# Second scan stage: two projection banks as one 1024-wide buffer

**Profile.** How to read it: one execution, slowest core, us unless ns; L and a number is a source line. 1 busy time by engine, 2 the same in 40 slices (tenths; PEclk the granted TensorE clock), 3 DMA queues, 4 the chain that set the end, 5 groups by cost and what they waited for, 6 DMA issues and landing times. The chain is left out here.

```text
span 4682.8 us, 40849 instructions
## 1 busy us (share of the span) xinstructions
PE 4121.8 (88%) x10016; PEld 1443.2 (31%) x10016; DVE 3772.8 (81%) x2998; ACT 2457.8 (52%) x2772; POOL 3502.6 (75%) x1079
## 2 busy tenths in 40 slices
PE   3899898998699999999999999999999999997888
PEld 1333333332233333333333333333333333332222
DVE  4888888886288888888888888888888888893555
ACT  2444444442455556555555555655555555544665
POOL 2888788885288888888988888888888888980000
PEclk8999999997599999999999999999999999997999
DMA  5555555554255655555555555555555555552222
GB/s 157 202 196 202 204 201 196 194 196 138 75 204 208 217 209 207 209 214 213 207 212 210 207 209 209 204 208 214 209 210 208 208 207 216 209 197 84 91 94 89
DMA packets 184767, 882.86 MB, mean 189 GB/s; under 512 B 24112, under 2 KB 32688, under 8 KB 118672
## 3 DMA queue, kind: packets, MB, share of 16 engines
q1 hardware_dynamic: 184720, 882.31, 52.4%
HBM read 845.87 MB, written 17.50 MB: 184 GB/s over the span
## 5 line engine op out<-in xcount | busy, mean ns | idle before, releaser
L595 POOL TENSOR_TENSOR prod<-hst,c_sb 128x2048 f32<-128x2048 f32 x512 | 2314.7, 4521 | 372.3 <-PE psum L987 238.0
L987 PE MATMUL psum<-prod,ident 128*128 128x512 f32 x4096 | 1985.0, 627 | 3.4 <-POOL prod L595 3.4
L1298 DVE TENSOR_TENSOR_SCAN hst<-dA,psum 128x1024 f32<-128x1024 f32 x576 | 1316.2, 2285 | 72.4 <-DVE psum L1277 49.0
L987 PEld LDWEIGHTS psum<-prod,ident 128*128 128x128 f32 x4096 | 784.3, 199 | 1183.4 <-issue 1103.5
L587 POOL TENSOR_TENSOR dbu<-dtu,dbu 128x1024 f32<-128x1024 f32 x448 | 1056.7, 2359 | 119.3 <-DVE dtu L1329 114.5
L1298 DVE TENSOR_TENSOR_SCAN hst<-psum,dbu 128x1024 f32<-128x1024 f32 x448 | 1019.2, 2275 | 13.6 <-POOL dbu L587 13.3
L1277 DVE TENSOR_TENSOR psum<-dtu,psum 128x1024 f32<-128x1024 f32 x576 | 701.6, 1218 | 230.9 <-PE psum L969 230.9
L1005 PE MATMUL psum<-xin,wpre 128*128 128x512 f32 (+1 forms) x960 | 521.0, 653 | 55.9 <-DMA wpre<-w_m 23.6
L699 ACT ACTIVATE psum<-dt,wpost 128x1024 f32<-128x1024 f32 x336 | 375.3, 1117 | 314.9 <-DVE hst L1298 314.0
L685 ACT ACTIVATE dA<-dt,wpost 128x1024 f32<-128x1024 f32 x432 | 491.2, 1137 | 8.5 <-ACT dt L788 8.4
L969 PE MATMUL psum<-rows,ident 32*128 32x512 f32 x1152 | 345.8, 678 | 149.2 <-DVE hst L1298 149.1
(11 more groups left out here) (159 smaller groups left out, 3341.3 us busy)
## 6 DMA issues: line engine op xcount, KB each, us to landing
c_sb<-bc_scratch SPq DMA_DIRECT2D x512, 1024.0 KB, 4.6
dbu<-bc_scratch SPq DMA_DIRECT2D x448, 512.0 KB, 5.4
gsp<-g_scratch SPq DMA_DIRECT2D x64, 512.0 KB, 3.7
xin<-xin SPq DMA_DIRECT2D x64, 255.8 KB, 5.2
wpre<-w_m SPq DMA_DIRECT2D x48, 322.0 KB, 4.9
wpre<-w_m SPq DMA_DIRECT2D x16, 386.0 KB, 5.0
wpost<-v_m SPq DMA_DIRECT2D x48, 104.0 KB, 4.4
bc_scratch<-rows SPq DMA_DIRECT2D x32, 128.0 KB, 2.5
```

Of the source, the lines that this page charges most:

```text
L595: nc.gpsimd.tensor_tensor(prod[RING_OF[q.par][k]][:], hst[RING_OF[q.par][k]][:], c_sb[k % 2][:], ALU.mult).then_inc(ph.prod, 1)
L987: i = nc.tensor.matmul(ypsum[:, h, :], ident[:], prod[RING_OF[q.par][k]][:, j, h * HL:(h + 1) * HL], start=False, stop=(k == NS // 2 - 1 a ...
L1298: nc.vector.tensor_tensor_scan(hst[RING_OF[q.par][s // 2]][:, s % 2, :], decay, term, 0.0, ALU.mult, ALU.add).then_inc(ph.scan, 1)
```

**Timings so far.**

- time, median of 3 runs: 4689.39 us
- time of the profiled execution / its span: 4684.63 us / 4682.8 us
- mean granted TensorE clock of the core: 0.938 of full speed
- 2000 to 2120 us, within the second scan stage: TensorE busy: 109.50 of 120 us
- VectorE busy: 106.51 of 120 us
- GpSimd busy: 106.60 of 120 us
- ScalarE busy: 71.58 of 120 us
- granted clock in that stretch: 0.97

**Reference program.**

```python
residual = hidden if residual is None else hidden + residual
hidden = rmsnorm(residual, norm_w[i])
# the mixer:
xz = x @ in_w
u, z = jnp.split(xz, 2, axis=-1)
uc = silu(conv4(u) + cb)                    # causal, 4 taps, one filter per channel
x_dbl = uc @ xp_w                           # dt_r, Bm, Cm
dt = softplus(dt_r @ dt_w + dt_b)
# per channel (128) and state (16), over the 1024 tokens:
h = exp(dt * A) * h + (dt * uc) * B
y = sum over the states of h * C, + uc * Dp
hidden = (y * silu(z)) @ out_w
```

**Change tried.** Banks 6 and 7 become one buffer `pp` of 1024 tokens. It is used five times an item, whole: scale, z, x, step size (dt), B and C; the step-size chain and the output projection use it too, in between. The z projection runs its two halves in different row tiles (partitions 0 to 63 and 64 to 127), which reads the shifted copy of the input that the convolution uses. The step-size chain is done whole, in five operations, where it was two chains of five halves. The norm's scale is done at the start of an item for the item two ahead. The output projection moves from slots 6 and 7 to slot 5, the residual from slots 7 and 8 to slot 5. The stage gets functions of its own (`scan_m1`) on ScalarE, TensorE and VectorE; SyncE and GpSimd keep theirs with other slots and counts.

```diff
-            xp = [sb(f"xin{p}", [P, 4 + L], to=st) for p in range(2)]
+            xp = [sb(f"xin{p}", [P, 8 + L], to=st) for p in range(2)]
+        pp = psum[:, 6:8, :]
+        pp_flat = pp.rearrange("p a b -> p (a b)")
-        m1 = Phase("m1", N_M1, 10, 2)
-        UPDATED_OF = {"m2": 4 * B, "m1": 2 * B}
+        m1 = Phase("m1", N_M1, 5, 1)
+        UPDATED_OF = {"m2": 4 * B, "m1": B}
 # SyncE: shift, one column more, and two slots earlier
-                sp.dma_start(xp[m.par][C:P, 5:4 + L], xp[m.par][0:C, 4:3 + L])
+                sp.dma_start(xp[m.par][C:P, 5:5 + L], xp[m.par][0:C, 4:4 + L])
-                        if k == (7 if m1_kind else 4) and left > 1:
+                        if k == (5 if m1_kind else 4) and left > 1:
 # GpSimd: the next block's scaled input after product 3, not 5
-                in_step = 5 if ph.kind == "m1" else 2
+                in_step = 3 if ph.kind == "m1" else 2
 # ScalarE, scan_m1
+                def z_out(m):
+                    act.wait_ge(ph.pre_mm, use_count(m, Z))
+                    wait(act, ph.dtu, m.n)
+                    nc.scalar.activation(raw[:, 1, :], pp_flat, ACT.Copy).then_inc(ph.pre_ev, 1)
...
+                def log_part(m):
+                    act.wait_ge(ph.ex, m.n + 1)
+                    act.wait_ge(ph.pre_ev, use_count(m, BC))
+                    nc.scalar.activation(pp_flat, expx, ACT.Square, bias=half_b).then_inc(ph.sqk, 1)
+                    nc.scalar.activation(logs, expx, ACT.Ln, bias=one_c).then_inc(ph.ln, 1)
+                def front(m, s):       # of item q + 1
+                    if s == 1:  z_out(m)
+                    if s == 3:  x_out(m)
+                    if s == 4:  silus(m)
+                    if s == 6:  dt_out(m)
+                    if s == 7:  exp_part(m); bc_out(m)
+                    if s == 9:  log_part(m)
+                    if s == 13: dt_copy(m)
+                        if s == 0 and left > 1:
+                            scale_out(q + 2)
+                        if s == 10 and left > 1:
+                            square_in(q + 3)
 # TensorE, scan_m1
+                def project_z(m):
...
+                    pe.wait_ge(ph.pre_ev, use_count(m, Z) - 1)
+                    for h in range(2):
+                        rows_h = HALF[h]
+                        i = nc.tensor.matmul(pp[:, h, :], w[rows_h, W_Z:W_Z + DI], x[rows_h, 4 + h + h * HL:4 + h + (h + 1) * HL],
+                                             start=True, stop=True)
+                def project_dt(m):
+                    o = ph.col["dt"]
+                    pe.wait_ge(ph.us, 2 * m.n + 1)
+                    pe.wait_ge(ph.pre_ev, use_count(m, DT) - 1)
+                    if not (m.k is None and m.c == 0):
+                        pe.wait_ge(ph.post_ev, up + m.n - 1)      # the residual has read pp
...
+                def project_bc(m):
+                    pe.wait_ge(ph.pre_ev, use_count(m, BC) - 1)   # Abs and Relu have read pp
...
+                def front(m, s):       # of item q + 1
+                    if s == 1:  project_z(m)
+                    if s == 2:  project_x(m)
+                    if s == 6:  project_dt(m)
+                    if s == 7:  project_bc(m)
+                        if s == 0 and left > 1:
+                            scale(q + 2)
+                        if s == 5:
+                            skip_term(q)
+                            if not first:
+                                project_out(q + -1, ...)
+                        if left > 0:
+                            front(q + 1, s)
+                        for item, k, h in sums.get(s, ()):        # as before
 # VectorE, scan_m1
+                early = {10: 1, 11: 3, 12: 4}
+                late = {9: 0, 10: 2}
+                    for s in range(NS):
+                        if s in BY_DVE:
+                            input_term(q, s)
+                        if left > 0 and s in early:
+                            step_size(q + 1, early[s])
+                        states(q, s)
+                        if not first and s == 4:
+                            gated(q + -1)
+                        if not first and s == 5:
+                            residual(q + -1)
+                        if left > 0 and s in late:
+                            step_size(q + 1, late[s])
```

More of the change, by code:

```diff
@@ L310, in __init__, with rows_ready, scale_count, use_count @@
                 self.late = 0 if kind == "m1" else 1
-            def rows_ready(self, eng, m):
+            def rows_ready(self, eng, m, use=None):
                 if self.kind == "m1":
-                    eng.wait_ge(self.pre_ev, self.pre_uses * m.n + self.bc_use + 2)
+                    eng.wait_ge(self.pre_ev, use_count(m, use))
                 else:
                     eng.wait_ge(self.hi, m.n + 1)
+        def scale_count(m):
+            return 1 if m.k is None and m.c == 0 else 5 * m.n - 3
+        def use_count(m, use):
+            return 5 * m.n + 2 + use
+        Z, X, DT, BC = range(1, 5)
         m2 = Phase("m2", N_M2, 8, 4)
-        m1 = Phase("m1", N_M1, 10, 2)
-        UPDATED_OF = {"m2": 4 * B, "m1": 2 * B}
+        m1 = Phase("m1", N_M1, 5, 1)
+        UPDATED_OF = {"m2": 4 * B, "m1": B}
         def g_par(s):
@@ L375, in load_pre @@
             def load_pre(ph, m):
-                wait(sp, ph.pre_ev, ph.pre_uses * ((m + -2).n + 1))
+                if ph.kind == "m2":
+                    wait(sp, ph.pre_ev, ph.pre_uses * ((m + -2).n + 1))
+                elif not (m.k is None and m.c < 2):
+                    sp.wait_ge(ph.pre_ev, use_count(m + -2, BC))
                 w = ph.col["width"]
@@ L388, in shift @@
                 sp.wait_ge(ph.xp, m.n + 1)
-                sp.dma_start(xp[m.par][C:P, 5:4 + L], xp[m.par][0:C, 4:3 + L]).then_inc((ph.shift0, ph.shift1)[m.par], 16)
+                sp.dma_start(xp[m.par][C:P, 5:5 + L], xp[m.par][0:C, 4:4 + L]).then_inc((ph.shift0, ph.shift1)[m.par], 16)
             def save_rows(ph, m):
-                ph.rows_ready(sp, m)
+                ph.rows_ready(sp, m, BC)
                 carry_wait(sp, passed)
@@ L584, in input_term @@
                     if j == 0:
-                        pool.wait_ge(ph.dtu, 2 * q.n + 2)
+                        pool.wait_ge(ph.dtu, q.n + 1 if ph.kind == "m1" else 2 * q.n + 2)
                     pool.wait_ge(ph.b_in[b], 16 * uses(DBU_OF, b, q.half, q.par, j))
@@ L597, in block_in @@
                 def block_in(m):
-                    wait(pool, ph.pre_mm, ph.pre_uses * ((m + -2).n + 1))
+                    if ph.kind == "m2":
+                        wait(pool, ph.pre_mm, ph.pre_uses * ((m + -2).n + 1))
+                    elif not (m.k is None and m.c < 2):
+                        pool.wait_ge(ph.pre_mm, use_count(m + -2, X))
                     dst = xp[m.par][0:C, 4:4 + L]
@@ L862, in scan_part, with scan_m1, decay_sb, decay_ps @@
                 over_scans(act, ph.items, body)
+            def scan_m1(ph):
+                act.preload_act_table_set(LN_EXP)
+                def decay_sb(q, s):
+                    i = BY_DVE.index(s)
+                    if i == 0:
+                        act.wait_ge(ph.dt, q.n + 1)
+                        act.wait_ge((ph.wpost0, ph.wpost1)[q.par], 16 * (q.half + 1))
+                    item, before = divmod(i - 3, ND)
+                    wait(act, ph.scan, NS * (q.n + item) + BY_DVE[before] + 1)
+                    nc.scalar.activation(dA[i % 3][:], dt[q.par][:], ACT.Exp,
+                                         scale=wpost[q.par][:, V_A + s:V_A + s + 1]).then_inc(ph.da_sb, 1)
+                def decay_ps(q, s):
+                    wait(act, ph.scan, NS * q.n + s - 1)
+                    nc.scalar.activation(bbc_flat[1], dt[q.par][:], ACT.Exp,
+                                         scale=wpost[q.par][:, V_A + s:V_A + s + 1]).then_inc(ph.da_ps, 1)
+                def square_in(m):
+                    act.wait_ge(ph.post_ev, m.n + 1)
+                    if not (m.k is None and m.c == 0):
+                        act.wait_ge(ph.pre_mm, scale_count(m + -1))
+                    nc.scalar.activation(square, R[:, bass.ds(m.image * L, L)], ACT.Square).then_inc(ph.sq, 1)
+                def scale_out(m):
+                    wait(act, ph.xp, m.n)
+                    act.wait_ge(ph.pre_mm, scale_count(m))
+                    nc.scalar.activation(rstd, pp_flat[0:C, :], ACT.Ln, bias=eps_c[0:C, :]).then_inc(ph.pre_ev, 1)
+                    act.wait_ge(ph.pre_ev, scale_count(m))
+                    nc.scalar.activation(rstd, rstd, ACT.Exp, scale=-0.5).then_inc(ph.rstd, 1)
+                def z_out(m):
+                    act.wait_ge(ph.pre_mm, use_count(m, Z))
+                    wait(act, ph.dtu, m.n)
+                    nc.scalar.activation(raw[:, 1, :], pp_flat, ACT.Copy).then_inc(ph.pre_ev, 1)
+                def x_out(m):
+                    act.wait_ge(ph.pre_mm, use_count(m, X))
+                    nc.scalar.activation(raw[:, 0, :], pp_flat, ACT.Identity,
```

(264 more changed lines are left out.)

**Effect.** Change in run time: +2.5%.

The changed kernel takes 4804.86 us (median; 4799.19 to 4808.77), the kernel before 4687.24 us beside it: the ratio is 1.0249, 95% interval 1.0231 to 1.0266. It is slower by 118 us, outside the predicted range and on the other side.

A forecast was written before the change was run, and what follows sets the result against it. VectorE was taken to set the pace in the second scan stage, with TensorE feeding it; terms of -1.3, -1.2, +0.5, +1.7 and -0.3 us, taken as -0.8 an item over 48 items, gave 38 us, so 4650 us, between 4605 and 4705.

The forecast's parts named there:

- the wait for ScalarE's Square: Before VectorE's first step-size operation, second half-chain: one bank serves both halves; with one chain the wait goes, -1.3 us an item.
- the wait of the input term of state 10: VectorE's 1.54 us wait at state 10: VectorE gets there later by itself, about 0.3 is left, -1.2 us an item.
- the wait of y: VectorE before the gate: from 1.73 to about 0.2 us; together with input term 4's longer wait, +0.5 us an item.
- a wait at the residual: After scan 5: skip term and output projection take 3.9 us against one scan of 2.2, so +1.7 us an item.
- the step-size operations and residuals, whole for halves: VectorE: ten operations of 0.68 us become five of 1.22, two residual halves one; by estimate, with overlap, -0.3 us.
- The input term of state 4: Second half of the x projection, 1.98 us, now ahead of state 4's spread: waits 2.0 more; with y's shorter wait, +0.5.
- The sum: Ledger of one item in the second scan stage: -0.6 to -0.9 us, say -0.8, over 48 items: 38 us.
- the chain of handovers on the shared buffer: Output projection to B/C projection one after the other; at 2 us an item more, about 4745 us; slower by over 0.2%: 0.24.
- a late spread of state 8: TensorE's spread of state 8 comes late as well if the shared buffer's handovers cost 2 us an item more than counted.

**Why the prediction was wrong.**

The forecast was 4650 us, a gain; the changed kernel took 4804.86, a loss of 118. The main cause is TensorE's clock. The change makes TensorE idle for 4.26 us in one piece in every item, ahead of the spread of state 14 (the matmul that copies the state's row of B over the partitions); the granted clock then falls to half, and in half of the items it falls again 17 us later, in the stretch where VectorE waits for TensorE. Items take 64.3 us on average, against 61.45 before. With zero-weight matmuls put into TensorE's idle time, so that the granted clock stays at 1.00, items take 60.7 us in the changed kernel and still 61.45 in the old one. So the change itself gained about 0.7 us an item, and the clock took 3.6. In whole times the two filled kernels take 4631.64 and 4683.87 us.

Point by point:

- That the wait for ScalarE's Square would go (1.3 us an item), that the wait of the input term of state 10 (VectorE's multiplication of the spread row) would shrink from 1.54 to 0.3 us, and the wait of y, the gate's multiplication, from 1.73 to 0.2: all held. They measured 0.0, 0.28 and 0.0 us.
- That a wait at the residual would come, 1.7 us, behind the skip term and the output projection: it came, with 1.97 us.
- That the step-size operations and residuals, whole for halves, would save 0.3 us: VectorE's busy time fell from 54.7 to 54.3 us an item.
- The step that failed: the waits for TensorE were worked out from matmul durations at full clock, and no term was put in for a slower one. The input term of state 4 was to wait 2.0 us more. Over the 44 items it waited 3.8 us on average for 0.7, up to 5.65. The input term of state 15, for which the sum has nothing, waited 2.6 us for 0.0, between 1.8 and 3.6. With TensorE's idle time filled the two wait 2.7 and 0.1 us: at full clock the 2.0 us were right. The difference, 3.6 us an item, is what the clock took.
- What made TensorE stand still: the step-size chain was packed between the scans of states 9 and 12, just where TensorE waits for VectorE, and the scale left slots 10 and 11. With the five step-size operations spread over slots 9 to 14 the idle time fell from 4.26 to about 2.3 us. That the scale, two pieces of 1.12 us before, makes up the rest is argued and was not tried.
- The sum: the terms as given add up to 0.6 us an item, and the 0.8 that was used has no term for the rest. With the clock held in both kernels the gain is 0.74 us, so the forecast gain was near what the change is worth at full clock. Of the 52 us between the two filled kernels about 33 come from the 44 items of the loop, and about 16 from the start of the stage, which the forecast didn't count.
- The sign of it was in the trace of before: 3.38 us of idle time in every item, and the sums behind it taking 5.00 us for 3.70. It cost nothing there. With three matmuls put into that idle time the old kernel took 4830.51 us, since the drop moved 8 us on, to a place where VectorE waits for TensorE.
- The way to the other side that the prediction named was the chain of handovers on the shared buffer, with a late spread of state 8 as its sign. It isn't the cause: the input term of state 8 waits 0.0 us in the changed kernel, the filled one has all the handovers and takes 4631.64 us, and with the step-size operations merely spread out, and no matmul added, the changed kernel took 4666.24 us, faster than the kernel before.

What stays open: why the clock falls in the spread of state 2 in some items and not in others. With four matmuls added at slot 12, TensorE does the same work there with 0.7 us of idle time in both, and some items have a drop and some have none. One more matmul ahead of that spread was enough to hold the clock in all of them.

**What to carry to other kernels.**

When a change moves work off a TensorE that is nearly full, look for the longest idle time that it leaves in one piece, and for what runs behind it; a drop of the clock cost nothing here where nobody waits for TensorE, and up to 6.6 us of a 60 us item where VectorE does. Spread the other engine's work so that TensorE's idle time comes in short pieces, or fill it with harmless matmuls, in every such place: in the kernel before, filling one alone moved the drop to a worse one and cost 142 us. Compare kernels by items at full clock first, and then ask what the clock does to each.

**What the runs showed of the hardware.**

The clock fell behind idle times of very different lengths: 4.26, 3.38, 1.94 and 1.92 us in one piece, and also with no more than 0.7 us just before it. The same idle time didn't always bring a drop: with the step-size operations spread out, 2.2 to 2.6 us of it brought one in 23 of 44 items and none in 21. Matmuls with zero weights held it: 1.00 over 2600 us. The Trainium skill ("TensorE: Matmul & The Clock Gate", HAM oscillation) describes a loop that pays the return to full clock once in every pass, behind a recurring idle time; the kernel before agrees, with one drop in every item.

The two halves of z in different row tiles run side by side: at full clock four records took 1.13 us together in the changed kernel, where each half of two records took 1.12 us before. The Trainium skill ("TensorEngine Tiling (Array Packing)", Theoretical Speedup) gives up to 2 times for a contraction of at most 64 rows; the trace agrees.
